# The order of units in four 16-wide attentions: the second quad's first query half comes second

## The edit

The units are taken in another order: (1, 0) comes second instead of sixth. Pieces 0 to 10 still belong to the first unit; pieces 11 to 21 now belong to (1, 0), 22 to 48 to (0, 1). The last two projections stand earlier among the first steps. SyncE sends the stack of (1, 0) ahead of that of (0, 1), and for each later step the stacks that are still missing ahead of the maxima instead of behind them. The steps that turn finished rows back and make the output are moved to units where their inputs exist.

```diff
-QUAD_UNITS = [(0, 0), (0, 1), (1, 1), (2, 1), (3, 1), (1, 0), (2, 0), (3, 0)]
+QUAD_UNITS = [(0, 0), (1, 0), (0, 1), (1, 1), (2, 1), (3, 1), (2, 0), (3, 0)]
...
-    order = ("p0 p1 p2 p3 v0 p4 m0 m1 m2 p5 m3 m4 m5 v1 m6 m7 m8 p6 m9 m10 v2 m11 m12 m13 t0 p7 "
+    order = ("p0 p1 p2 p3 v0 p4 m0 m1 m2 p5 m3 m4 m5 p6 m6 m7 m8 v1 m9 m10 p7 m11 v2 m12 m13 t0 "
              "m14 m15 m16 v3 m17 m18 m19").split()
...
-    then(3, 1, "r2")
-    then(5, 1, "r3")
-    then(6, 1, "r0")
+    then(2, 1, "r0")
+    then(4, 1, "r2")
+    then(6, 1, "r3")
     if factor:
-        then(6, 0, "f0")
+        then(7, 0, "f0")
     else:
-        then(6, 0, "y4")
-        then(7, 0, "y6")
+        then(7, 0, "y4")
+        then(7, 1, "y6")
...
-            stack(0, 1)
+            stack(1, 0)
             sp.dma_start(ks[SPLIT:WITH_MAX, :, :, :].rearrange("i a h t -> i (a h t)"), core.ones_rows
                          ).then_inc(ones_in, 16)
             for u in range(NU):
+                if u < 2:
+                    stack(u, 1)
+                elif u < QUADS:
+                    stack(u, 1)
+                    stack(u, 0)
                 place_max(u)
-                if u < QUADS - 1:
-                    stack(u + 1, 0)
-                    stack(u + 1, 1)
...
-                if n == 2:
+                if n == 0:
                     dve.wait_ge(projected, len(PROJECTIONS))
```

## The program it belongs to

```python
# tokens per batch and batches are merged by the caller: 1024 tokens, D = 256, H = 16, HD = 16
q = (x @ Wq.T).reshape(b, s, H, HD)
k = (x @ Wk.T).reshape(b, s, H, HD)
v = (x @ Wv.T).reshape(b, s, H, HD)
scores = jnp.einsum('bqhd,bkhd->bhqk', q, k) / np.sqrt(HD)
scores = jnp.where(causal, scores, jnp.finfo(scores.dtype).min)
probs = jax.nn.softmax(scores, axis=-1)
out = jnp.einsum('bhqk,bkhd->bqhd', probs, v).reshape(b, s, d)
return out @ Wo.T
```

## Where the time went without the edit

| what | before |
|---|---|
| median of three runs | 3219.05 us (3218.86 to 3220.03) |
| profiled execution, its own time | 3221.68 us |
| its span | 3220.0 us |
| TensorE (PE) busy | 3014.3 us, 94% |
| VectorE (DVE) busy | 1385.6 us, 43% |
| ScalarE (ACT) busy | 1117.2 us, 35% |
| GpSimd (POOL) busy | 590.2 us, 18% |

### One profiled run, no edit

The page is one execution under the profiler, slowest core; times in us unless marked ns, Lnnn a source line. Parts: engine busy times, 40 slices in busy tenths (PEclk is TensorE's granted clock), DMA queues, the critical chain, the costliest instruction groups (busy, mean ns, idle before and its releaser), DMA issues. The chain is left out here.

```text
span 3220.0 us, 42439 instructions
## 1 busy us (share of the span) xinstructions
PE 3014.3 (94%) x15959; PEld 1866.8 (58%) x15959; DVE 1385.6 (43%) x3343; ACT 1117.2 (35%) x2004; POOL 590.2 (18%) x821
## 2 busy tenths in 40 slices
PE   7989999889999999999999999999999999989846
PEld 3444456534546556556677777866767768644413
DVE  6757325585134113311334334323333332277497
ACT  3635414446122112111344444223333333136432
POOL 2030021120001222222000000013333331130163
PEclk9999999999979999999999999999999999999999
DMA  3021000120102332232000000000000000120131
GB/s 85 25 61 46 25 23 26 18 64 3 47 4 66 92 92 59 84 91 81 10 16 11 16 16 32 13 30 11 16 11 15 16 32 12 36 61 22 56 126 59
DMA packets 70518, 129.40 MB, mean 40 GB/s; under 512 B 15918, under 2 KB 43920, under 8 KB 70048
## 3 DMA queue, kind: packets, MB, share of 16 engines
q1 hardware_dynamic: 68396, 125.12, 13.1%
q10 hardware_dynamic: 1920, 1.57, 0.4%
HBM read 99.55 MB, written 1.54 MB: 31 GB/s over the span
## 5 line engine op out<-in xcount | busy, mean ns | idle before, releaser
L186 POOL TENSOR_SCALAR shift<-mv 128x1 f32<-128x1 f32 (+1 forms) x98 | 22.0, 224 | 1505.1 <-DVE scale L171 1504.9
L2205 DVE TENSOR_TENSOR L1f_inner<-L1f_ps_up,L1f_gate 128x512 f32<-128x512 f32 x96 | 66.4, 691 | 358.4 <-PE L1f_ps_up L2104 358.3
L1537 ACT ACTIVATE L2b_tanh<-L2b_ps_scores,L2b_inverse 128x512 f32<-128x512 f32 x192 | 110.7, 580 | 301.8 <-PE L2b_ps_scores L1495 301.8
L2186 ACT ACTIVATE L1f_gate<-L1f_ps_gate 128x512 f32<-128x512 f32 x96 | 57.4, 598 | 395.7 <-PE L1f_ps_gate L2085 395.7
L1134 ACT ACTIVATE L0f_weights<-L0f_ps_scores 128x1024 f32<-128x1024 f32 (+1 forms) x192 | 149.7, 812 | 111.3 <-PE L0f_ps_scores L966 84.3
L2068 POOL TENSOR_TENSOR L1f_inner<-L1f_inner,L1f_weight 128x512 f32<-128x512 f32 x96 | 119.3, 1267 | 360.4 <-DMA L1f_weight<-combine 345.3
L1882 ACT ACTIVATE L2a_probs<-L2a_ps_scores,L2a_negmax 128x128 f32<-128x128 f32 (+7 forms) x128 | 94.9, 741 | 252.2 <-DVE L2a_negmax L1920 252.2
L1504 PEld LDWEIGHTS L2b_ps_out<-L2b_v,L2b_weights 128*128 128x128 f32 x1152 | 141.3, 193 | 33.7 <-issue 28.5
L1837 PE MATMUL L2a_ps_out<-L2a_v,L2a_probsT 128*128 128x128 f32 x1152 | 149.8, 275 | 0.8 <-DVE L2a_rows L1935 0.6
L1495 PE MATMUL L2b_ps_scores<-L2b_q,L2b_k 128*128 128x512 f32 (+3 forms) x384 | 147.4, 487 | 1.0 <-DVE L2b_q L1597 0.8
L1504 PE MATMUL L2b_ps_out<-L2b_v,L2b_weights 128*128 128x129 f32 x1152 | 143.7, 277 | 2.9 <-POOL L2b_weights L1413 2.8
(11 more groups left out here) (644 smaller groups left out, 6305.7 us busy)
## 6 DMA issues: line engine op xcount, KB each, us to landing
L1f_w<-in_L1f_w SPq DMA_DIRECT2D x32, 384.0 KB, 3.5
L1f_weight<-combine SPq DMA_DIRECT2D x32, 384.0 KB, 4.5
L1f_weight<-combine SPq DMA_DIRECT2D x32, 256.0 KB, 4.6
scan_spread_b<-bc SPq DMA_DIRECT2D x16, 512.0 KB, 4.5
scan_spread_c<-bc SPq DMA_DIRECT2D x16, 512.0 KB, 3.8
L0f_qs<-L0f_part SPq DMA_DIRECT2D x96, 64.0 KB, 2.6
experts_early<-in_L1f_w SPq DMA_DIRECT2D x16, 384.0 KB, 3.7
L2a_early<-in_L2a_w SPq DMA_DIRECT2D x16, 384.0 KB, 2.9
```

The source lines that it names most:

```text
L1537: nc.scalar.activation(tanhs[u % 3][:, at:], ps_scores[u % 3][:, at:], ACT.Tanh, scale=inverse[e][:, NT + kt:NT + kt + 1]).then_inc(capped, 1)
```

## Forecast, written ahead of the run

At each attention's start neither TensorE nor VectorE alone was taken to bound the kernel; TensorE waited for maxima and stacks. Of about 9 us lost, roughly 4.5 us return per attention, 18 us in four: 3202 us, range 3188 to 3217.

## On the chip

| | before | after |
|---|---|---|
| median of 11 runs on the same chips | 3220.31 us | 3212.39 us |
| lowest to highest | 3213.49 to 3224.99 us | 3207.06 to 3218.61 us |
| profiled execution, its own time | 3221.68 us | 3207.06 us |
| its span | 3220.0 us | 3205.3 us |

A forecast was written before the change was run, and what follows sets the result against it.

The forecast's parts named there:

- main term: At the start of each 16-wide attention: roughly 4.5 us come back per attention, 18 us in four.
- TensorE is held up by VectorE's maxima and by late stacks in the first unit: First attention's start: TensorE waits for maxima, 0.61 us each, and stacks, once 2.67 us; 18 maxima there become two.
- About 9 us are lost per attention: Each attention's start: 6.5 us of idling and slow running, plus some slow clock after it; roughly 4.5 us come back.
- The idling that stays comes without the slow clock: Start of each attention after the change: 4 to 5 us of TensorE idling stay, without the slow clock.
- The 2.67 us for the stacks go: First attention: TensorE's single wait for the next quad's stacks, 2.67 us, goes because they are sent earlier.
- The strongest way to the other side: Third unit's maxima queue behind 24 stack transfers; TensorE waits 6 us per attention, time 3228 us; slower given 0.08.
- The work stays the same: Whole change: work is unchanged, only VectorE's load moves, acting four times, at the start of each 16-wide attention.

## Review

### Why the prediction was right about the side, and sized its main term wrongly

The change makes the kernel faster by 0.3% (3220.3 to 3212.4 us). 3202 us were forecast, with a range of 3188 to 3217 us that holds the measured time; the gain is half of the 18 us that were forecast.

**The main cause.** No part makes up half of the gain; the largest that the traces show is TensorE's clock, about 3.6 us of the 9.8 us by which the four attentions are shorter. From the first scores of an attention to its first turned output, the kernel before takes 22.3 us where the granted clock stays at 1.00 (2.4 GHz), and 25.6, 24.6 and 24.9 us in the first, second and fourth attention, where it falls to half (1.2 GHz) for 7 to 10 us: 3.3, 2.3 and 2.6 us over 22.33. The second had no wait for a stack. In the fourth the first product on the late stack started 11.5 us after the first scores, when VectorE was still splitting maxima (until 12.3 us), so these two losses are the clock's. In the first that product started 13.4 us after the first scores. From there to the turned output it took 12.20 us; the same stretch took 10.83 us at full clock, in the old order with products of zeros added. So by estimate 1.4 of the 3.3 us are the clock's, and 1.9 us had been lost when the stack landed. The same 1.9 us went when the old order had its stacks sent early, although the clock was at half for as long (6.8 us). So the clock cost 6.2 us before. The changed kernel loses 2.6 us in this way in one execution (one unit, 14.38 us instead of 11.78) and 2.2 us in another.

The rest of the 9.8 us: 1.9 us for that late stack; some 3 us by the new order at a clock of 1.00, from the first scores to the last turned output, 0.3 to 0.4 us in each of the two attentions that feed a low-rank factor and 1.1 to 1.3 us in each of the two that end in an output product; and 1.3 us ahead of the scores.

That the clock costs this time, and not only a wait, was seen by adding work. In the old order with the second quad's stacks sent early, no wait for a stack was left in the four units; the clock fell in all of them and they took 98.3 us in sum, and the kernel as long as before within the interval (ratio 0.9992, 0.9981 to 1.0003). With useless products of zeros beside the maxima the same units came to 22.33 us twice and to 24.15 and 24.05 us where the clock still fell, and the kernel was faster than the one before (0.9983, 0.9974 to 0.9992). These are one trace each, and the two intervals overlap, so the clock's cost is shown for the units and not for the whole kernel.

The whole runs say that the clock is not all. In 50 runs of the kernel before that were timed beside the experiments, the mean granted clock is 0.9815 and the mean time 3222.4 us, in 16 of the changed kernel 0.9844 and 3212.8 us, 9.6 us less. With products of zeros the old order reached as high a clock, 0.9842 with its stacks late and 0.9847 with them early, and still took 3220.3 and 3218.8 us. A clock as high and no late stack brought 3.7 us there (against 3222.5 us beside it); what the products of zeros cost by themselves where the clock falls was not measured.

Point by point:

- *TensorE is held up by VectorE's maxima and by late stacks in the first unit; 18 maxima move away, and the wide unit's 27 spread over a narrow unit.* Right, and VectorE's size too: 29 maxima at 0.61 us and some 2 us of splitting were to take about 20 us, and VectorE's last maximum of that unit ends 20.7 us after the first scores (67.4 against 46.7 us). TensorE's work beside them was put too low: it was busy for 17.69 us and not about 15, so 3.16 us of idling stayed there and not 4 to 5; the second unit adds 1.64 us.
- *About 9 us are lost per attention, of which 4.5 us come back, 18 us in four.* This step failed, in three ways. The loss was read as TensorE's idle time plus its slow running, as if each microsecond of both moved the end. While VectorE bounds a unit, slow products and waits run beside its maxima: against the 22.3 us of the undisturbed unit the first attention lost 3.3 us, not 9. Of the 9 us, 2.5 us were put down to slow clock after 64.1 us without a row: the clock is at half there for 0.7 us more and at 1.00 from 64.8 us on. And one attention was multiplied by four: the second had no wait for a stack and lost 2.3 us, the third no slow clock and nothing, the fourth 2.6 us. The parts that the prediction named, waits and slow clock at the start, gave 5.5 us in the four attentions and not 18.
- *The idling that stays comes without the slow clock.* Half right. The clock held in five of the eight narrow pairs of two executions of the change. It fell in the others among the same short waits: in one execution behind a wait of 0.94 us in the third attention, and not behind the same wait in the other three.
- *The 2.67 us for the stacks go.* Right, and worth 1.9 us in the first attention, but little alone: without these waits, in the old order, the kernel gained nothing that can be told from none. They are needed in the new order: with the maxima sent ahead of the stacks again the stack came 4.66 us late, and the kernel took 3225.9 us, slower than the one before (ratio 1.0016, 1.0003 to 1.0028).
- *The strongest way to the other side, the third unit's maxima queued behind 24 transfers, 6 us per attention.* It did not come: no score waited for a row of maxima after the change. The 0.7 us put for a transfer was the slow end of its own 90 to 150 GB/s, which give 0.4 to 0.7 us for 64 KB.
- *The work stays the same, and only the start of the attention matters.* This left out some 4.3 us, the 3 us and the 1.3 us of above. The output products of the second half now stand in the last unit; in two attentions a wait of 0.9 us for the last row of maxima went, and one of 0.3 us for an exponential. No run put these steps back alone. The earlier projections weigh more than the 1.3 us ahead of the scores: with the old first steps alone put back, the ratio was 0.9992 (0.9981 to 1.0004). In that trace the four attentions were 7.7 us longer. 4.3 us of it are in the fourth, where GpSimd's bias sum held up one VectorE operation for 2.79 us, TensorE waited for it, and the clock fell; 4.0 us are in the first, 2.9 us of them ahead of the scores, with the clock at half for 3.4 us. Why the clock fell there stays open. So the parts above do not simply add up: a change of the first steps moves the clock's losses too.

That 3212.4 us lies in the forecast range owes something to luck. The step that was to bring 18 us brought 5.5, and the other 4.3 us came from steps that the prediction had put at nothing.

The Trainium skill, on the page "TensorE: Matmul & The Clock Gate" under "A second HAM failure mode: psum-queue depth-cycling", describes a TensorE that stands still briefly and often between groups of products, as it goes through PSUM banks, and so swings between the two clocks. The traces agree: waits of 0.2 to 0.9 us for ring banks, and stretches at 0.76 to 0.93 between stretches at 1.00.

What stays open: which of several equal waits the clock falls behind, and why. The same instruction list lost it in one attention and kept it in another, and in one execution and not in the next, so a single trace says little about how much of the gain a next execution will show.

### What to carry to other kernels

Where TensorE waits for another engine every few products, look at the granted clock of the stretch ahead of its idle time, compare the same instruction list in a stretch where the clock held, and take the difference for the loss; idle time and slow running do not add up while another engine sets the pace. A pattern read in one of several repeated stages is worth checking in each of them before it is multiplied. Useless products are a cheap test of whether the clock is at work in a stage, as added work takes no wait away by itself; here they shortened the units, and no gain of the whole kernel by them alone was clear of noise.

### What the runs showed of the hardware that had not been expected

- Half clock came right behind a wait of less than 1 us: in the third attention after the change TensorE was busy for 17.61 of 20.76 us at 1.00, stood still for 0.94 us, and ran at half clock from 677 to 684 us. The same wait in the other three attentions was followed by full clock.
- A VectorE operation on 16 columns with one input named twice, 0.17 us alone, took 2.79 us beside a GpSimd sum over 2048 columns and ended with it; beside GpSimd's operations over 512 columns (1.15 to 1.2 us) such operations on 16 columns took up to 1.18 us in the changed kernel too.
